# Edge softmax of a graph network: sums per node by a same-node matrix, blocks joined after the loop, and two and a half slots of eight multiplied by ScalarE

### What is the reference?

```
w_m = (efeat @ W_msg + b_msg).reshape(E, 16, 16)
w_a = (efeat @ W_attn + b_attn).reshape(E, 16, 16)
h_src = feat[src][:, :, None]
e1, e2 = w_m * h_src, w_a * h_src           # 256 channels of each per edge
seg_max = segment_max(e2, dst)
ex = exp(e2 - seg_max[dst])
ft = segment_sum(e1 * (ex / segment_sum(ex, dst)[dst]), dst)
x = layernorm(x + ft.sum(axis=1))           # then two relational layers, not touched
```

### What was edited?

Each block's slots are now added with two matrices in place of the identity and the first-slot diagonal: `same` (1 where two rows of the block end at the same last row of their node) and `same_first`, so a row's sums come out as those of the whole node within the block. VectorE makes both, and `holds`, from a table row that a broadcast DMA brings. The running maximum is turned back, copied to SBUF by ScalarE, and multiplied by `holds`, which gives every row the maximum at its node's last row in the block; two small products keep the maxima at each block's border. The drop factor on GpSimd and ScalarE, the four scans and eight transposes of the sums go, and the blocks are joined after the loop: border factors behind it, and in the next stage a gather of first ends, scans over 123 blocks, and a scatter. ScalarE multiplies half a slot more, in three parts: slot 0, half of slot 2 (eight instructions), and, behind its copy of the maximum, slot 1. VectorE's predicated copy moves behind the maximum of the slots, and the scans of the maximum ahead of the weighing.

```diff
-ACT_SLOTS = (0, 1)
-VEC_SLOTS = tuple(s for s in range(SLOTS) if s not in ACT_SLOTS)
+ACT_PARTS = ((0, 0, FEATS), (2, 0, FEATS // 2), (1, 0, FEATS))
+VEC_PARTS = ((2, FEATS // 2, FEATS),) + tuple((s, 0, FEATS) for s in range(3, SLOTS))
...
-        m.restart_table = nc.dram_tensor("restart_table", (ROWS,), F32, kind="Internal").ap()
+        m.row_table = nc.dram_tensor("row_table", (BLOCKS, 2 * 128), F32, kind="Internal").ap()
...
+                chain(v.scalar_tensor_tensor(m.keep[:, 0:128], begin[:, :], float(EDGES), m.keep[:, 0:128], ALU.is_lt, ALU.mult))
+                chain(v.tensor_scalar(row_facts[:, 0, :], m.keep[:, 0:128], -1.0, -LOWEST, ALU.add, ALU.mult))
+                chain(v.tensor_tensor(upto[:, :], m.keep[:, 1:129], column_no[0:BLOCKS, :], ALU.mult))
+                chain(v.tensor_tensor(upto[:, :], column_no[0:BLOCKS, :], upto[:, :], ALU.subtract))
+                chain(v.tensor_tensor_scan(row_facts[:, 1, ::-1], m.keep[:, 1:129][:, ::-1], upto[:, ::-1], 127.0, ALU.mult, ALU.add))
...
-                        at_least(sp, drop_ready, n1 - 2)
-                        sp.dma_start(restart[u1][:, :], m.restart_table[bass.ds(n1 * 128, 128)].partition_broadcast(128)).then_inc(restart_in[u1], 16)
-                    if is_block(n4):
-                        sp.wait_ge(out_ready, n4 + 1)
-                        sp.dma_start(m.row_sums[bass.ds(n4 * 128, 128), :], stored[u4][:, :, :].rearrange("p k c -> p (k c)")).then_inc(out_stored[u4], 16)
+                        at_least(sp, peak_run, 2 * (n1 - 2))
+                        sp.dma_start(row_facts[u1][:, :, :].rearrange("p k r -> p (k r)"),
+                                     m.row_table[bass.ds(n1, 1), :].rearrange("a w -> (a w)").partition_broadcast(128)).then_inc(facts_in[u1], 16)
+                    if is_block(n2):
+                        sp.wait_ge(out_ready, n2 + 1)
+                        sp.dma_start(m.row_sums[bass.ds(n2 * 128, 128), :], stored[u2][:, :]).then_inc(out_stored[u2], 16)
...
-                    fetch_x(range(u * SLOTS, u * SLOTS + 4))
-                    if is_block(o1):
-
-                        pool.wait_ge(peak_run, 3 * o1 + 3)
-                        pool.wait_ge(restart_in[v1], 16 * p1 + 16)
-                        at_least(pool, joined, o1 - 2)
-                        g.tensor_tensor(drop[v1][:, :, :], m.peak[v1][:, :, 0:128],
-                                        restart[v1][:, :].unsqueeze(1).broadcast_to([128, 2, 128]), ALU.add).then_inc(restarted, 1)
-                        pool.wait_ge(restarted, o1 + 1)
-                        g.tensor_tensor(drop[v1][:, :, :], drop[v1][:, :, :], m.peak[v1][:, :, 1:129], ALU.subtract).then_inc(drop_ready, 1)
-                    fetch_x(range(u * SLOTS + 4, u * SLOTS + SLOTS))
+                    fetch_x(range(u * SLOTS, u * SLOTS + SLOTS))
...
-                    if is_block(o1):
-                        act.wait_ge(drop_ready, o1 + 1)
-                        a.activation(drop[v1][:, :, :], drop[v1][:, :, :], ACT.Exp).then_inc(drop_raised, 1)
-                    if is_block(n):
-                        at_least(act, summed, n - 2)
-                        a.activation(first_slot[u][:, :], m.ident[:, :], ACT.Copy, scale=m.lead[:, bass.ds(n, 1)]).then_inc(first_ready, 1)
...
                     if is_block(o2):
                         act.wait_ge(summed, o2 + 1)
-                        at_least(act, sums_turned, o2 - 2)
-                        a.activation(sums[v2][:, :], sums_ps[:, :], ACT.Copy).then_inc(sums_ready, 1)
+                        at_least(act, out_stored[v2], 16 * p2)
+                        a.activation(stored[v2][:, :], sums_ps[:, :], ACT.Copy).then_inc(out_ready, 1)
                     if is_block(n2):
                         act.wait_ge(picked, n2 + 1)
                         a.activation(m.edge_ids[:, bass.ds(n2, 1), :, :].rearrange("p a s c -> p (a s) c"), ids[u2], ACT.Copy).then_inc(kept, 1)
-                    for i in range(1, NA):
+                    for i in range(1, NA - 1):
                         times_source(i)
-                    if is_block(o3):
-                        act.wait_ge(joined_turned, o3 + 1)
-                        at_least(act, out_stored[v3], 16 * p3)
-                        a.activation(stored[v3][:, :, :], back_ps, ACT.Copy).then_inc(out_ready, 1)
                     chunk_high()
                     chunk_mid()
+                    if is_block(n):
+                        act.wait_ge(run_turned, n + 1)
+                        at_least(act, ends_made, n)
+                        a.activation(run[:, :], back_ps, ACT.Copy).then_inc(run_taken, 1)
+                    times_source(NA - 1)
+                a.activation(holds[:, 128:129], m.ident[:, 127:128], ACT.Copy).then_inc(constant_made, 1)
                 steps(act, step)
+                act.wait_ge(gap_ready, 1)
+                a.activation(m.decay[:, :, :], m.decay[:, :, :], ACT.Exp).then_inc(gap_raised, 1)
 
             @block.tensor
...
                                 pe.wait_ge(weighed, o + 1)
-                                pe.wait_ge(first_ready, o + 1)
-                                at_least(pe, sums_ready, o)
-                            last = t.matmul(sums_ps[:, :], first_slot[v][:, :] if s == 0 else m.ident[:, :], pair[v][:, s, :, :].rearrange("p c n -> p (c n)"),
+                                pe.wait_ge(nodes_marked, 3 * o + 2)
+                                at_least(pe, out_ready, o)
+                            last = t.matmul(sums_ps[:, :], same_first[v][:, :] if s == 0 else same[v][:, :], pair[v][:, s, :, :].rearrange("p c n -> p (c n)"),
...
-                    weigh_for_act(1)
-                    if is_block(o2):
-                        pe.wait_ge(sums_ready, o2 + 1)
-                        at_least(pe, joined, o2)
-                        for k in range(4):
-                            last = t.transpose(sums_t_ps[:, k, :], sums[v2][:, k * 128:(k + 1) * 128], m.ident[:, :])
-                        last.then_inc(sums_turned, 1)
+                    for i in range(1, NA):
+                        weigh_for_act(i)
                     if is_block(n):
-                        pe.wait_ge(peak_run, 3 * n + 3)
+                        pe.wait_ge(peak_run, 2 * n + 2)
                         for h in range(2):
-                            last = t.transpose(run_ps[:, h * 128:(h + 1) * 128], m.peak[u][:, h, 1:129], m.ident[:, :])
+                            last = t.transpose(back_ps[:, h * 128:(h + 1) * 128], m.peak[u][:, h, 1:129], m.ident[:, :])
                         last.then_inc(run_turned, 1)
+                        pe.wait_ge(run_taken, n + 1)
+                        pe.wait_ge(nodes_marked, 3 * n + 3)
+                        at_least(pe, shifted, n)
+                        t.matmul(run_ps, holds[:, 0:128], run[:, :], start=True, stop=True).then_inc(run_held, 1)
+                        for h in range(2):
+                            last = t.matmul(ends_ps[:, h, bass.ds(n, 1), :].rearrange("p a e -> p (a e)"), run[:, h * 128:(h + 1) * 128], holds[:, 0:129:128], start=True, stop=True)
+                        last.then_inc(ends_made, 1)
                     for i in range(2):
                         weigh_for_vec(n1, u1, i)
-                    if is_block(o3):
-
-                        pe.wait_ge(joined, o3 + 1)
-                        at_least(pe, out_ready, o3)
-                        for k in range(4):
-                            last = t.transpose(back_ps[:, k, :], m.carried[v3][:, k, :], m.ident[:, :])
-                        last.then_inc(joined_turned, 1)
                     add_slots(v1, o1, range(0, EARLY))
+                pe.wait_ge(constant_made, 1)
                 steps(pe, step)
...
+
+                        dve.wait_ge(facts_in[u], 16 * q + 16)
+                        at_least(dve, ends_made, n)
+                        end_of = row_facts[u][:, 1, :]
+                        v.tensor_tensor(same[u][:, :], end_of, m.own_end[:, bass.ds(n, 1)].broadcast_to([128, 128]), ALU.is_equal).then_inc(nodes_marked, 1)
+                        dve.wait_ge(nodes_marked, 3 * n + 1)
+                        v.tensor_tensor(same_first[u][:, :], same[u][:, :], m.lead[:, bass.ds(n, 1)].broadcast_to([128, 128]), ALU.mult).then_inc(nodes_marked, 1)
+                        v.tensor_scalar(holds[:, 0:128], end_of, m.row_id[:, 0:1], None, ALU.is_equal).then_inc(nodes_marked, 1)
...
+                    if is_block(n):
+
+                        dve.wait_ge(peak_turned, n + 1)
+                        at_least(dve, run_turned, n - 2)
+                        at_least(dve, peak_run, 2 * n)
+                        before = m.peak[(u - 1) % RING]
+                        for h in range(2):
+                            v.tensor_tensor_scan(m.peak[u][:, h, 1:129], row_facts[u][:, 0, :], peak_t_ps[:, h, :],
```

(143 more changed lines are left out.)

49 lines of the change are left out of this document (21 added, 28 removed).

### Where does the old version spend its time?

One profiled execution on the slowest core, in us unless ns is written; L12 is line 12 of the kernel. 1 busy time (PEld: TensorE's weight loads), 2 busy tenths in 40 slices (PEclk: granted clock), 3 DMA queues, 4 the chain that ended last, 5 costly groups with the idle time before them and its releaser, 6 DMA issues. The chain is left out here.

```text
span 3244.9 us, 42500 instructions
## 1 busy us (share of the span) xinstructions
PE 2513.8 (77%) x9839; PEld 1219.5 (38%) x9917; DVE 2715.0 (84%) x4184; ACT 2096.0 (65%) x6024; POOL 2108.2 (65%) x2036
## 2 busy tenths in 40 slices
PE   1168878887777778888888882699999739999990
PEld 0023333333333333333333332444444324444440
DVE  7289999999999999999999978588888817888883
ACT  0178778787777777877777752366666416666651
POOL 8688888888888888885222215277777247777743
PEclk9589999999999999999999995699999959999995
DMA  2122222222222222222111113434333122333320
GB/s 72 44 59 76 69 75 60 71 76 68 75 68 70 61 75 68 75 70 65 45 43 44 45 36 88 86 101 101 100 101 97 47 63 80 92 91 93 93 69 18
DMA packets 159354, 229.61 MB, mean 71 GB/s; under 512 B 51888, under 2 KB 107517, under 8 KB 159024
## 3 DMA queue, kind: packets, MB, share of 16 engines
q1 hardware_dynamic: 89238, 170.04, 16.4%
q0 software_dynamic: 70032, 58.66, 9.4%
HBM read 161.51 MB, written 66.82 MB: 70 GB/s over the span
## 5 line engine op out<-in xcount | busy, mean ns | idle before, releaser
L632 POOL DMA_INDIRECT record<-in_x,edge_in x758 | 874.0, 1153 | 218.2 <-issue 206.0
L1500 POOL DMA_INDIRECT got<-projected,message_at x720 | 695.1, 965 | 321.1 <-issue 217.9
L784 PE MATMUL bank<-pair,ident 128*128 128x512 f32 x1722 | 846.2, 609 | 0.0
L692 ACT ACTIVATE pair<-bank,runs 128x32 f32<-128x32 f32 x3936 | 726.4, 335 | 71.6 <-PE bank L796 71.5
L1533 PE MATMUL bank<-hot,x_parts 128*128 128x512 bf16 x2730 | 643.7, 380 | 45.9 <-ACT hot L1567 39.5
L865 DVE TENSOR_TENSOR pair<-bank,runs 128x512 f32<-128x512 f32 x738 | 463.9, 684 | 47.9 <-PE bank L804 47.5
L784 PEld LDWEIGHTS bank<-pair,ident 128*128 128x128 f32 x1722 | 328.3, 196 | 259.7 <-issue 252.6
L1533 PEld LDWEIGHTS bank<-hot,x_parts 128*128 128x128 bf16 x2808 | 276.2, 102 | 390.8 <-issue 133.1
L1563 ACT ACTIVATE distance<-layer_facts,minus_line 128x1024 bf16<-128x1024 f16 x312 | 341.0, 1140 | 39.0 <-DMA layer_facts<-fact_table 35.0
L1633 DVE SCALAR_TENSOR_TENSOR typed<-layer_facts,group_no,bank 128x512 f32<-128x512 uint8 x312 | 233.2, 748 | 135.4 <-PE bank L1541 128.1
L731 ACT ACTIVATE pair<-pair 128x1024 f32<-128x1024 f32 x246 | 246.7, 1051 | 110.6 <-DVE pair L922 110.5
(11 more groups left out here) (302 smaller groups left out, 3407.7 us busy)
## 6 DMA issues: line engine op xcount, KB each, us to landing
layer_facts<-fact_table SPq DMA_DIRECT2D x156, 512.0 KB, 3.7
row_sums<-stored SPq DMA_DIRECT2D x123, 256.0 KB, 2.1
records<-record SPq DMA_DIRECT2D x33, 816.0 KB, 4.1
record<-in_x,edge_in POOLq DMA_INDIRECT x806, 2.3
got<-projected,message_at POOLq DMA_INDIRECT x720, 2.4
restart_at<-restart_table SPq DMA_DIRECT2D x123, 64.0 KB, 3.1
edge_in<-in_edges SPq DMA_DIRECT2D x33, 216.0 KB, 2.7
inverse_rows<-inverse_table SPq DMA_DIRECT2D x48, 96.0 KB
```

What stands on the lines that cost most here:

```text
L632: pool.indirect_dma_start(m.record[t][:, c, X_AT:X_AT + FEATS], None, d.x, bass.IndirectOffsetOnAxis(m.edge_in[t][:, c, FEATS:FEATS + 1], ...
L692: last = a.activation(pair[u1][:, s, :, f * FEATS:(f + 1) * FEATS], act_ps[:, :].rearrange("p (c n) -> p c n", c=2)[:, :, f * FEATS:(f + 1 ...
L784: last = t.matmul(sums_ps[:, :], first_slot[v][:, :] if s == 0 else m.ident[:, :], pair[v][:, s, :, :].rearrange("p c n -> p (c n)"), star ...
L1500: pool.indirect_dma_start(got[i][:, s, :], None, m.projected[k], bass.IndirectOffsetOnAxis(m.message_at[:, n, s:s + 1], 0)).then_inc(got_i ...
```

### How long did it take before?

| | us |
|---|---|
| time, median of three runs | 3232.84 |
| the profiled execution's own time | 3246.66 |
| its span in the profile | 3244.9 |

### What happened to the run time?

New time over old: 1.0772, so slower.

The kernel after the change takes 3484.33 us in the median (3478.52 to 3490.23, eight runs) against 3232.4 us before: a ratio of 1.0772 (95% interval 1.0759 to 1.0785). It is slower by 252 us. The profiled execution after took 3482.35 us, its span is 3480.3 us; before it was 3244.9.

A forecast was written before the change was run, and what follows sets the result against it. It took a ring of ScalarE and TensorE to bound the loop instead of VectorE: 27 turns losing 1.67 us (45), 96 losing 0.7 (67), joining about 10, so 3233 + 122 = 3355 us, likely between 3250 and 3420.

The forecast's parts named there:

- the ring: In each loop turn, ScalarE's and TensorE's program orders, through which the maximum must pass, form the longest path: 15.3 us against 13.63.
- The bound moves from VectorE to a ring of ScalarE and TensorE: In the block loop, VectorE stops being the bound and idles each turn; maximum's turn-back waits behind third product, 0.4 us.
- the forecast 1.3: In the block loop, VectorE loses scans, a copy and half a multiplication, gains three operations: a relief of 1.3 us.
- The ring takes 15.3 us: In a turn without chunk work, estimated pieces from the start of TensorE's turn to its last slots total 15.3 us.
- Turns with chunk work take 15.5 us: In the loop, 96 turns lose 0.7 us (67), ScalarE's chunk piece being partly hidden; 27 turns without lose 1.67 (45).
- The joining behind the loop adds about 10 us: Gather, scans and scatter that join the blocks add about 10 us.
- The other side: TensorE's hold, border products and slots hide under VectorE's subtraction: turns 14.0 or 14.25 us, about 3200 us; chance of faster 0.2.

### Why the prediction named the ring and came out 129 us short

The main cause of the slowdown: the half slot given to ScalarE, with the product for its next part behind it, put a second wait of TensorE for ScalarE ahead of turning the running maximum back. That made a ring of these two engines the longest path of a turn, and TensorE's idle time in that ring lets its clock fall to 1.2 GHz for a part of most turns (93 of 122).

The kernel took 3232.4 us before the change and 3484.3 after it. In a later session, in which the kernel before took 3239.0, it took 3172.6 us with ScalarE back at two slots and everything else kept, and 3270.2 with the half slot kept and TensorE's waits filled with products that nobody uses. So of the 252 us about 214 hang on the clock, and 31 to 38 are left for the ring at the full clock and the work around the loop; the change itself was not run in the later session, and each such difference is known to about 7 us.

The forecast of 3355 us held nothing for the clock, 214 us, and its other terms came out 85 us too high, since with the clock held up the kernel took 3270. That the two errors have opposite signs is luck: it made the miss 129 us.

- *The bound moves from VectorE to a ring of ScalarE and TensorE, through the third product and the turn-back behind it.* The path was right, though the larger part of the loss, the clock, was not in it. VectorE's busy time in a turn without chunk work went from 13.20 to 12.44 us, 0.8 rather than the forecast 1.3, and the turn got longer all the same. Taking the turn-back out from behind the third product alone gave 13.64 us for 14.46 where the clock was full, and 3326.6 us in all.
- *The ring takes 15.3 us.* This step failed, in both directions. All of TensorE's terms were priced at the full clock, and they do not stay there. The timelines of after, for a turn with the clock at 1.00 (2048.90 to 2063.36 us) and one of the slow ones (1706.30 to 1723.37), each term from the end of the one ahead of it to its own end, in us:

| term | forecast | full-clock turn | common slow turn |
|---|---|---|---|
| four products, one slot, eight transposes | 2.75 | 2.44 | 2.44 |
| to ScalarE's second part | 5.2 | 5.12 | 5.05 |
| half slot | 1.5 | 1.64 | 1.57 |
| third product | 0.4 | 0.44 | 0.72 |
| turn-back | 0.5 | 0.22 | 0.43 |
| ScalarE's copy | 0.45 | 0.42 | 0.42 |
| product with `holds`, with its wait | 0.6 | 0.91 | 1.27 |
| border products | 0.5 | 0.34 | 0.64 |
| two products for VectorE | 0.6 | 0.35 | 0.67 |
| three slots | 2.8 | 2.58 | 3.86 |
| sum | 15.3 | 14.46 | 17.07 |

The sum at the full clock was put 0.8 us too high, mostly because products of TensorE that follow each other overlap (two of 256 and 512 columns add 0.35 us, not 0.6). What the forecast lacked altogether is the last column: 2.6 us more in a slow turn than in a full-clock one, 1.3 of them in the slots. The fall can be read in these rows of after:

```profile
1713.79 1.57 ACT L715 ACTIVATE pair<-bank,runs 128x32 f32<-128x32 f32 x8
...
1715.50 0.58 PE L815 MATMUL bank<-coded_w,turned_feats 99*128 99x512 bf16 x1 [1.75 <-ACT pair L715]
1715.88 0.63 PE L850 MATMUL bank<-ident,run_peak 128*128 128x128 f32 x2
1716.55 0.38 ACT L778 ACTIVATE run_rows<-bank 128x256 f32<-128x256 f32 x1 [1.19 <-PE bank L850]
...
1716.98 1.22 PE L855 MATMUL bank<-run_rows,holds 128*128 128x256 f32 x2 [0.47 <-ACT run_rows L778]
1717.99 0.85 PE L857 MATMUL bank<-holds,run_rows 128*128 128x2 f32 x4
1718.24 2.29 DVE L933 TENSOR_TENSOR pair<-pair,bank 128x2048 f32<-128x2048 f32 x1 [2.12 <-PE bank L855]
...
1719.30 1.92 PE L803 MATMUL bank<-pair,same_node_first 128*128 128x512 f32 x2
...
1721.01 2.36 PE L803 MATMUL bank<-pair,same_node 128*128 128x512 f32 x4
...
```

and in the same instructions of the full-clock turn, after:

```profile
2059.39 1.64 ACT L715 ACTIVATE pair<-bank,runs 128x32 f32<-128x32 f32 x8
...
2061.08 0.39 PE L815 MATMUL bank<-coded_w,turned_feats 99*128 99x512 bf16 x1 [1.74 <-ACT pair L715]
2061.31 0.38 PE L850 MATMUL bank<-ident,run_peak 128*128 128x128 f32 x2
2061.73 0.38 ACT L778 ACTIVATE run_rows<-bank 128x256 f32<-128x256 f32 x1 [0.70 <-PE bank L850]
...
2062.35 0.67 PE L855 MATMUL bank<-run_rows,holds 128*128 128x256 f32 x2 [0.66 <-ACT run_rows L778]
...
```

The product with `holds` takes 1.22 us in one and 0.67 in the other, the idle time ahead of the third product is 1.75 and 1.74 us, and ScalarE's work takes no more time in the slow turn (half slot 1.57 us against 1.64, copy 0.38 in both). Between 1715.50 and 1718.30 the granted clock is 0.50. Whether a turn falls is not read from that turn alone; over the loop most do. That the waits are what lets the clock fall is shown by filling them: with 16 unused products a turn in them the clock was 1.00 from the second turn of the loop on, and a turn took 14.49 us in the mean, against 16.22. The Trainium skill, page "TensorE: Matmul & The Clock Gate", section "A second HAM failure mode: psum-queue depth-cycling", describes a kernel whose array idles for short times between groups of products and whose clock then swings between the two levels; this trace agrees, with single waits of at most 1.8 us before the fall.

- *Turns with chunk work take 15.5 us, 0.7 more than before, those without 15.3, 1.67 more.* Measured as means after: 16.40 for the first 93 turns, which hold the chunk work, and 15.65 for the other 29, of which 11 run wholly at the full clock. With the clock held up they took 14.54 (14.61 before the change) and 14.33 (13.60). So at the full clock the stretch with chunk work lost nothing, where 67 us were forecast, and the rest lost 0.7 us a turn, less than half of its 1.67: here lies most of the 85 us.
- *The joining behind the loop adds about 10 us.* It added 5.1, though the first gather of the nodes' last rows starts 43.9 us after the last subtraction instead of 23.8. What absorbed the other 15 us is open.
- *The other side: the ring closes over VectorE's subtraction in 14.0 us.* It did not happen; TensorE's slots stay in the ring, and even at the full clock a turn took 14.46.
- The range ended at 3420 us, 64 below the time measured. It held errors of the terms and nothing for the clock of the engine whose waits the change lengthens.

### What carries over to other kernels?

Before giving an idle engine a share of a bound engine's work, follow what the program order of a third engine puts behind that share: here 1.6 us of work for ScalarE, placed ahead of a hand-over, cost 312 us over 123 turns, while the rest of the change alone was worth 2.1%. When a change lengthens TensorE's waits, price its later products at both clock levels and give the forecast a branch for each. A few products into an unused bank, placed in the waits, tell in one run how much of a slowdown is the clock.

### What was not expected of the hardware?

TensorE's clock fell to 1.2 GHz in most turns of a loop in which TensorE was busy 317 of 400 us, after single waits of at most 1.8 us; the mean clock over the 122 turns was 0.88. In the loop of before it was busy 322 of the same 400 us and the mean clock was 0.98, though single waits were longer there: 40 were over 1.5 us, and one, for a copy of ScalarE's in a turn with chunk work, took 4.78. So in these two traces neither the longest single wait nor the busy time of a long stretch tells the loop that loses its clock. In a full-clock turn without chunk work TensorE stands idle 3.2 of 14.46 us after and 2.1 of 13.63 before; whether this is what decides is not shown. With 16 small products more a turn in the waits it stayed at 1.00, and 400 us held 27.6 turns instead of 24.7.
